# Combination weights kept by slot in DRAM and loaded during the last expert

## The diff under test

combT is kept in DRAM with the slot as the first index instead of the block, so that a partition of the load reads one contiguous run. The raw-weight buffers become one tile, `raw`, that lives on through `combine`. When the last expert's weights of a piece are split, SyncE loads a part of combT over them, five parts in all, 32 KB in each partition. The last eight blocks of the residual go to the space of `slots2T` that the last group of experts leaves, behind the second of those loads. The store of the expert before the last now stands behind these loads in SyncE's order. `combine` then loads only expert rows, takes the weights from `raw` and the residual from `early`, and its loop is written out (before, rounds 1 to 6 of 0 to 7 were a hardware loop).

```diff
+PIECES = 4
+RAW1 = DC * 2 * (HID // PIECES)
+RAW2 = HID // P // PIECES * D
+RAW = PIECES * (RAW1 + RAW2)
...
-    ct_dram = dram("combT", [NB, P, P])
+    ct_dram = dram("combT", [P, NB, P])
...
-            early = slots2T[:].rearrange("p k c b j -> p (k c b j)")[:, 0:EARLY * D].rearrange("p (g d) -> p g d", d=D)
+            early = slots2T[:].rearrange("p k c b j -> p (k c b j)").rearrange("p (g d) -> p g d", d=D)
+            ct_landed = sem(experts_ctx, "ct_landed", 16)
...
+            raw = sb(experts_ctx, "expert_raw", [P, RAW])
...
                 for j in reversed(range(JT)):
                     b = 8 * (t * JT + j)
-                    sp.dma_start(ct_dram[b:b + 8, bass.ds(d * S1, S1), :].rearrange("b s d -> b (s d)"), ct[t][:, j, :]
+                    sp.dma_start(ct_dram[bass.ds(d * S1, S1), b:b + 8, :].rearrange("s b d -> b s d"), ct[t][:, j, :]
                                  ).then_inc(ct_stored[t].sem, 16)
...
-    raw1 = [sb(ctx, f"raw1_{i}", [P, DC, 2, W]) for i in range(PIECES)]
-    raw2 = [sb(ctx, f"raw2_{i}", [P, CH, D]) for i in range(PIECES)]
+    raw1 = [raw[:, i * RAW1:(i + 1) * RAW1].rearrange("p (c g w) -> p c g w", c=DC, g=2) for i in range(PIECES)]
+    raw2 = [raw[:, PIECES * RAW1 + i * RAW2:PIECES * RAW1 + (i + 1) * RAW2].rearrange("p (c d) -> p c d", c=CH)
+            for i in range(PIECES)]
...
             over_experts(sp, body)
+
+            ct_of = ct_dram.rearrange("p b n -> p (b n)")
+            n_ct = NB * P
+            for i in range(PIECES):
+                sp.wait_ge(w1_lo.sem, w1_lo.at(NX - 1, i + 1))
+                sp.dma_start(raw[:, i * RAW1:(i + 1) * RAW1], ct_of[:, i * RAW1:(i + 1) * RAW1]).then_inc(ct_landed.sem, 16)
+                if i == 1:
+                    sp.wait_ge(xl.sem, xl.at(NX - 1, 1))
+                    sp.dma_start(early[:, EARLY:NB, :], res_dram[EARLY * P:NB * P, :].rearrange("(g p) d -> p g d", p=P)
+                                 ).then_inc(res_landed.sem, 16)
+            sp.wait_ge(w2_lo.sem, w2_lo.at(NX - 1, PIECES))
+            sp.dma_start(raw[:, PIECES * RAW1:n_ct], ct_of[:, PIECES * RAW1:n_ct]).then_inc(ct_landed.sem, 16)
             for e in (E2 - 2, E2 - 1):
                 store(NX - E2 + e, E1 - 1, e)
             sp.wait_ge(o_stored.sem, o_stored.n * NX)
-            sp.wait_ge(res_landed.sem, 16 * (EARLY // ROUND))
+            sp.wait_ge(res_landed.sem, 16 * (EARLY // ROUND + 1))
+            sp.wait_ge(ct_landed.sem, 16 * (PIECES + 1))
...
-    ct = [sb(ctx, f"c_ct{i}", [P, G, P]) for i in range(BUF)]
-    late = sb(ctx, "c_late", [P, NB - EARLY, D])
...
-    landed = [sem(ctx, f"c_landed{i}", 32) for i in range(BUF)]
+    landed = [sem(ctx, f"c_landed{i}", 16) for i in range(BUF)]
...
-        with eng.Fori(1, EARLY // ROUND) as r:
-            for i in range(BUF):
-                body(r, i)
-        for r in range(EARLY // ROUND, ROUNDS):
+        for r in range(1, ROUNDS):
             for i in range(BUF):
                 body(r, i)
...
                 sp.dma_start(o_sb[i][:], rows_of(o_dram, r, i)).then_inc(landed[i].sem, 16)
-                sp.dma_start(ct[i][:], ct_dram[bass.ds(r * ROUND + i * G, G)].rearrange("g p n -> p g n")).then_inc(landed[i].sem, 16)
-                if isinstance(r, int) and r == 0 and i == BUF - 1:
-                    sp.dma_start(late[:], res_dram[EARLY * P:NB * P, :].rearrange("(g p) d -> p g d", p=P)
-                                 ).then_inc(res_landed.sem, 16)
...
-                    pe.matmul(bank[i][g][:, 0:D], ct[i][:, g, :], o_sb[i][:, g, :], start=True, stop=True).then_inc(full.sem, 1)
+                    pe.matmul(bank[i][g][:, 0:D], raw[:, (r * ROUND + i * G + g) * P:(r * ROUND + i * G + g + 1) * P], o_sb[i][:, g, :], start=True, stop=True).then_inc(full.sem, 1)
...
-                    if isinstance(r, int) and r * ROUND >= EARLY:
-                        dve.wait_ge(res_landed.sem, 16 * (EARLY // ROUND + 1))
-                        x_of = late[:, r * ROUND + i * G + g - EARLY, :]
-                    else:
-                        x_of = early[:, bass.ds(r * ROUND + i * G + g, 1), :].rearrange("p o d -> p (o d)")
+                    x_of = early[:, bass.ds(r * ROUND + i * G + g, 1), :].rearrange("p o d -> p (o d)")
```

More of the change, by code:

```diff
@@ L117, in build @@
                 dispatch(nc, ctx, sb, ps, sem, ident, nhalf, eps, f_w_slot2, yn_dram, comb_dram, ct_dram, slots2T)
+            raw = sb(experts_ctx, "expert_raw", [P, RAW])
             with ExitStack() as ctx:
                 experts(nc, ctx, sb, ps, sem, ident, slots2T, f_w1, f_b1, f_w2, f_b2, o_dram, res_dram, early,
-                        res_landed)
+                        res_landed, raw[:], ct_dram, ct_landed)
             with ExitStack() as ctx:
-                combine(nc, ctx, sb, ps, sem, ct_dram, o_dram, res_dram, out, early, res_landed)
+                combine(nc, ctx, sb, ps, sem, o_dram, out, early, res_landed, raw[:], ct_landed)
 def setup_and_layer(nc, ctx, sb, ps, sem, free_semaphores, ident, nhalf, eps_ln, eps, x_rows, adj, wq, bq, wk, bk, wv, bv, wo, bo, w1, b1,
@@ L1405, in _, with experts @@
             over_groups(pool, body)
-def experts(nc, ctx, sb, ps, sem, ident, slots2T, w1, b1, w2, b2, o_dram, res_dram, early, res_landed):
-    PIECES = 4
+def experts(nc, ctx, sb, ps, sem, ident, slots2T, w1, b1, w2, b2, o_dram, res_dram, early, res_landed, raw, ct_dram,
+            ct_landed):
     CH = HID // P // PIECES
@@ L1475, in load @@
                     sp.wait_ge(w2_lo.sem, w2_lo.at(x - 1, i + 1))
-                sp.dma_start(raw2[i][:], w2x[bass.ds(x, 1), :, i * CH:(i + 1) * CH, :].rearrange(
+                sp.dma_start(raw2[i], w2x[bass.ds(x, 1), :, i * CH:(i + 1) * CH, :].rearrange(
                     "o p c d -> (o p) c d")).then_inc(raw2_landed[i].sem, 16)
@@ L1575, in split_w1 @@
                     act.wait_ge(u_full.sem, u_full.at(x - 1, (i + PIECES - 1) * CH))
-                nc.scalar.copy(w1s[i % 2][0][:], raw1[i][:]).then_inc(w1_hi.sem, 1)
+                nc.scalar.copy(w1s[i % 2][0][:], raw1[i]).then_inc(w1_hi.sem, 1)
             def rows_hi(x, k, e):
@@ L1624, in split_w1 @@
                 dve.wait_ge(w1_hi.sem, w1_hi.at(x, i + 1))
-                nc.vector.tensor_tensor(w1s[i % 2][1][:], raw1[i][:], w1s[i % 2][0][:].bitcast(F32), ALU.subtract).then_inc(w1_lo.sem, 1)
+                nc.vector.tensor_tensor(w1s[i % 2][1][:], raw1[i], w1s[i % 2][0][:].bitcast(F32), ALU.subtract).then_inc(w1_lo.sem, 1)
             def split_w2(x, i):
@@ L1632, in split_w2 @@
                     dve.wait_ge(down_done.sem, down_done.at(x - 1, i + 3))
-                nc.vector.tensor_copy(w2s[i % 2][0][:], raw2[i][:]).then_inc(w2_hi.sem, 1)
+                nc.vector.tensor_copy(w2s[i % 2][0][:], raw2[i]).then_inc(w2_hi.sem, 1)
             def rows_lo(x, k, e):
@@ L1689, in split_w2 @@
                 pool.wait_ge(w2_hi.sem, w2_hi.at(x, i + 1))
-                nc.gpsimd.tensor_tensor(w2s[i % 2][1][:], raw2[i][:], w2s[i % 2][0][:].bitcast(F32), ALU.subtract).then_inc(w2_lo.sem, 1)
+                nc.gpsimd.tensor_tensor(w2s[i % 2][1][:], raw2[i], w2s[i % 2][0][:].bitcast(F32), ALU.subtract).then_inc(w2_lo.sem, 1)
             def act_lo(x, i):
@@ L1704, in _, with combine @@
             over_experts(pool, body)
-def combine(nc, ctx, sb, ps, sem, ct_dram, o_dram, res_dram, out, early, res_landed):
+def combine(nc, ctx, sb, ps, sem, o_dram, out, early, res_landed, raw, ct_landed):
     G = 2
@@ L1753, in body @@
             def body(r, i):
-                pe.wait_ge(landed[i].sem, landed[i].at(r, 32))
+                pe.wait_ge(landed[i].sem, landed[i].at(r, 16))
                 for g in range(G):
```

## What the kernel has to compute

```python
disp1 = softmax(logits1, axis=2)                 # per block of 128 rows, 8*16 slots
comb1 = softmax(logits1 over all 128 slots)
slots = einsum('bGgd,bGges->bGesd', xg, disp1)
yn = l2norm(slots) * scale * gamma2
# second routing inside each group of experts: disp2, comb2 (16 slots by 4 x 4)
slots2 = einsum('bGksd,bGksem->bGkemd', yn, disp2)
u = einsum('bGkemd,kedh->bGkemh', slots2, w1) + b1      # 32 experts, 384 -> 2 x 1024
v, gate = split(u, 2, axis=-1)
o = einsum('bGkemh,kehd->bGkemd', v * gelu(gate), w2) + b2
out2 = einsum('bGkpd,bGksp->bGksd', o, comb2)
out = x + einsum('bGPd,bGgP->bGgd', out2, comb1)        # the residual rows x are added
```

## Where the time went without the edit

| | before |
|---|---|
| median of 3 runs | 3202.54 us (3198.05 to 3209.62) |
| profiled execution, its own time | 3206.89 us |
| its span | 3205.1 us |
| TensorE busy | 2945.6 us, 92% |
| VectorE busy | 1867.8 us, 58% |
| ScalarE busy | 1541.1 us, 48% |
| GpSimd busy | 1474.4 us, 46% |
| DMA moved | 320.75 MB, mean 100 GB/s |

### One profiled run, no edit

The page is one execution under the profiler, slowest core; times in us unless marked ns, Lnnn a source line. Parts: engine busy times, 40 slices in busy tenths (PEclk is TensorE's granted clock), DMA queues, the critical chain, the costliest instruction groups (busy, mean ns, idle before and its releaser), DMA issues. The chain is left out here.

```text
span 3205.1 us, 63021 instructions
## 1 busy us (share of the span) xinstructions
PE 2945.6 (92%) x21523; PEld 2821.3 (88%) x21523; DVE 1867.8 (58%) x2989; ACT 1541.1 (48%) x3982; POOL 1474.4 (46%) x1486
## 2 busy tenths in 40 slices
PE   3999999999999999999999858888799999999986
PEld 3899999999999999999999847777799999999982
DVE  4456556565655656565655525545476777777754
ACT  3354554545454554545454435455445554545430
POOL 0334444343434444343444434343276777676750
PEclk9999999999999999999999979899899999999999
DMA  4000101010100101010110123433466666666869
GB/s 125 29 24 29 39 25 44 25 44 23 42 27 25 44 25 44 25 44 23 35 34 25 34 82 107 123 104 93 147 212 203 213 199 209 205 217 206 264 224 365
DMA packets 289909, 320.75 MB, mean 100 GB/s; under 512 B 23688, under 2 KB 289416, under 8 KB 289800
## 3 DMA queue, kind: packets, MB, share of 16 engines
q1 hardware_dynamic: 281128, 307.17, 30.6%
q10 hardware_dynamic: 8704, 12.58, 1.1%
HBM read 260.97 MB, written 58.72 MB: 100 GB/s over the span
## 5 line engine op out<-in xcount | busy, mean ns | idle before, releaser
L1537 PE MATMUL u_bank<-x_in,x_w 128*128 128x256 f32 x4608 | 574.1, 283 | 5.6 <-DVE x_w L1625 5.6
L1537 PEld LDWEIGHTS u_bank<-x_in,x_w 128*128 128x128 f32 x4608 | 569.2, 192 | 5.8 <-issue 5.8
L927 POOL TENSOR_TENSOR hT_lo<-h_tmp,hT_hi 128x512 fp32r<-128x512 f32 x192 | 247.9, 1291 | 473.3 <-DVE hT_hi L815 473.3
L1694 POOL TENSOR_TENSOR x_aT<-x_act,x_aT 128x512 fp32r<-128x512 f32 x128 | 299.5, 2340 | 181.9 <-ACT x_aT L1602 181.9
L388 PE MATMUL m_bank<-yT_hi,w_hi 128*128 128x256 f32 x1152 | 339.6, 295 | 0.0
L388 PE MATMUL m_bank<-yT_lo,w_hi 128*128 128x256 f32 x1152 | 324.5, 282 | 0.0
L388 PE MATMUL m_bank<-yT_hi,w_lo 128*128 128x256 f32 x1152 | 323.7, 281 | 0.0
L1690 POOL TENSOR_TENSOR x_w<-raw,x_w 128x768 fp32r<-128x768 f32 x128 | 274.2, 2142 | 105.1 <-DVE x_w L1633 105.1
L661 ACT ACTIVATE h_tmp<-m_bank,b1c 128x256 f32<-128x256 f32 x384 | 160.8, 470 | 329.8 <-PE m_bank L388 329.4
L1593 ACT ACTIVATE x_gelu<-u_bank,x_b1T 128x256 f32<-128x256 f32 x256 | 121.9, 476 | 409.6 <-PE u_bank L1537 409.6
L1549 PE MATMUL o_bank<-x_w,x_aT 128*128 128x384 f32 x1536 | 287.8, 335 | 1.8 <-POOL x_aT L1694 1.8
(11 more groups left out here) (213 smaller groups left out, 7303.8 us busy)
## 6 DMA issues: line engine op xcount, KB each, us to landing
raw<-in_L_ffn_w_dram SPq DMA_DIRECT2D x384, 384.0 KB, 4.8
ws_raw<-in_L_ffn_w_slot_dram SPq DMA_DIRECT2D x32, 576.0 KB, 4.2
x_in<-in_x_dram SPq DMA_DIRECT2D x32, 384.0 KB, 3.4
x_res<-in_x_dram SPq DMA_DIRECT2D x32, 384.0 KB, 4.1
residual<-f_sb SPq DMA_DIRECT2D x32, 384.0 KB, 2.5
yn<-yn_sb SPq DMA_DIRECT2D x32, 384.0 KB, 2.5
d_yn<-yn SPq DMA_DIRECT2D x64, 192.0 KB
expert_out<-x_o SPq DMA_DIRECT2D x64, 192.0 KB, 3.1
```

Of the source, the lines that this page charges most:

```text
L927: nc.gpsimd.tensor_tensor(hT[i % 3][1][:], h_tmp[i % 2][:], hT[i % 3][0][:].bitcast(F32), ALU.subtract).then_inc(hl.sem, 1)
L1537: mm = pe.matmul(u_bank[n % BANKS][:, g, :], w1s[i % 2][a][:, c, g, c2 * P:(c2 + 1) * P], xT[e % 2][b][:, c, :], start=c == 0 and j == 0, ...
L1694: nc.gpsimd.tensor_tensor(aTs[i % 2][1][:], aT[i % 2][:], aTs[i % 2][0][:].bitcast(F32), ALU.subtract).then_inc(al.sem, 1)
```

## On the chip

Change in run time: -0.4%.

| | before | after |
|---|---|---|
| median | 3204.51 us (3197.99 to 3209.62, 8 runs) | 3192.39 us (3186.15 to 3199.23, 8 runs) |
| ratio, 95% interval | | 0.996 (0.9945 to 0.9975) |
| profiled execution, its span | 3206.89, 3205.1 us | 3193.55, 3191.5 us |
| combine: first load of expert rows to end of span | 3118.1 to 3205.1: 87.0 us | 3119.0 to 3191.5: 72.5 us |

The kernel is 12.1 us faster by the medians; the interval allows 8 to 18 us. The two traces differ by 13.6 us in their spans; there `combine` is 14.5 us shorter and begins 0.9 us later, so all that was gained lies in `combine`.

What follows compares the result with a forecast made beforehand. Combine was taken as bound by its DMA; 17 us for the loads removed, less 3 at its start and 0.5 in the last expert, gave about 13.5 us or slightly more: 3188 us, between 3182 and 3196.

Steps and rivals of the forecast that it cites:

- Combine is bound by its DMA: In combine's settled part: DMA engines full, share 1.08, moving 390 GB/s, while TensorE is busy 9.22 of 14 us.
- Both loads together are worth 14.8 us by bytes, 18.5 us by packet time; taken as 17: In combine: removing 5.76 MB gains 14.8 us at 390 GB/s, or 18.5 by packet time after the 1.08 overlap.
- The residual rows are worth 4 us: In combine: the late residual's 1.57 MB, counted within about 20 us for both loads, of which the weights were 16 us.
- About 3 us are lost at the beginning, where TensorE runs at half clock: At combine's start: TensorE at clock 0.57 paces transfers through its first round of products, taking about 3 us off the gain.
- The loads fit into the last expert, at a cost of 0.5 us: Last expert, DMA idle at least 10 us: last weights part needs about 3 us, a store waits behind; 0.5 us allowed.
- Stores by slot may slow dispatch: In dispatch: rows 32 KB apart; 0.5 us for each of 64 stores returns 32 us, about 3220 us; slower chance 0.04.

## Review

### Why the prediction was right

The main cause is that the 4.19 MB of combination weights left combine, the last stage, whose DMA engines were full. Moving the weights alone shortened that stage from 87.0 to 72.3 us, by 14.7 us; moving the last eight blocks of residual rows as well left it at 72.5 us. With the rows moved alone it took 84.5 us, so that the weights then gave 12.0 us. In all these kernels but the one before, the loop of combine is written out; what that gives was not tried by itself and is contained in the 14.7 us. The forecast was 3188 us, 14.5 us below the 3202.5 us known then; measured were 3192.4 us against 3204.5 us, 12.1 us less. The cause was right; that the size came out is in part luck, by two terms below that cancelled.

- *Combine is bound by its DMA.* Right. In the middle of the stage it moved 380 to 390 GB/s before and 397 GB/s after, where the packets' time came to 1.06 of the 16 engines' and TensorE was busy 27.2 of 35 us. That the stage has only four buffers was not varied; in the last expert after the change, loads into other buffers moved 398 GB/s at the same share, from 3090 to 3095 us.
- *Both loads together are worth 14.8 us by bytes, 18.5 us by packet time; taken as 17.* The weights alone come to 10.7 us by their bytes; the forecast put them at 16 us by their packets' time, which is 14.8 us if that too is divided by the overlap of 1.08. They measured 14.7 us with the residual rows still in combine and 12.0 us with them gone, so these runs do not decide between the two readings. Loading the same weights in packets of 1024 instead of 512 bytes shortened combine by 1.4 us, in one execution of each.
- *The residual rows are worth 4 us.* This is the term that was mis-sized. With the weights gone, combine took 72.3 us with these rows in it and 72.5 us without: nothing. Moved alone they shortened it by 2.5 us, in which the loop that was written out is contained.
- *About 3 us are lost at the beginning, where TensorE runs at half clock.* Right in size: with TensorE kept busy up to the first product, combine took 69.3 us instead of 72.5 us. Of this, 2.5 us are the first eight products, which took 5.17 us at a granted clock of 1.00 and 7.70 us where it began at 0.50; they also began 1.1 us sooner, as the first load landed after 3.1 us instead of 5.2 us, for a reason that is not shown. And this loss and the residual rows are one matter. The start of combine moved 4.23 MB in 14 us before and 2.86 MB after; the 1.37 MB that are missing are 3.5 us at 397 GB/s. The rows, 1.57 MB, had filled just that gap, so taking them out gained what the start then lost. The sum came out because the forecast counted both, with opposite signs.
- *The loads fit into the last expert, at a cost of 0.5 us.* They fit, at no cost that the traces show: the last rows waited 4.5 us, for TensorE, before and after, and combine began 4.4 us after the last product of the experts in both. With the weights kept by block, so that their last part comes in 512-byte packets, they waited 5.3 us, for the store behind those loads.
- *Stores by slot may slow dispatch.* No slowing shows: dispatch, from its first to its last store of the weights, took 316.2 to 316.9 us in three kernels that store by block and 314.0 to 320.4 us in five that store by slot.

The account of combine: 14.8 us for 5.76 MB at 390 GB/s, less 3.5 us at the start, plus 2.4 us for the next 46 us, in which 18.3 MB moved instead of 17.3; that is 13.7 of 14.5 us. Why the medians differ by 12.1 us and not 14.5 is not settled. What runs ahead of combine ended at 3114 to 3122 us in the eight traces, and the interval of the ratio covers both.

### What to carry to other kernels

Moving a load from a stage that its DMA engines bound to one where they stand idle was worth here at least its bytes at the settled rate of that stage (12.0 and 14.7 us for 10.7 us of bytes); the buffer it lands in must be free in time. But look at when the load runs: the one that filled a gap at the start of the stage was worth nothing (72.5 us without it, 72.3 us with it), and the gap stayed behind when it left. Where TensorE begins a stage after a pause, its half clock can pace the transfers too (here by 2.5 us), since every buffer that it frees late is a load that starts late.

### What the runs showed of the hardware

- Reads and writes in equal parts, in 1536-byte packets, moved 397 to 399 GB/s in the settled part of combine, on one core; with 512-byte packets of the weights among them 380 to 390, with 1024-byte packets 395. The Trainium skill, page "DMA: Bandwidth & Descriptors", section "Specifications", gives about 358 GB/s as the limit of HBM per core, half of what a stack gives to two cores; here, where the kernel ran on one core, the trace is above it, and the measurement decides.
- A load that stands ahead on the same queue can cost more than its bytes. The residual rows behind the first loads of combine cost 7.4 us instead of 4.0 once TensorE was kept busy: they pushed the next load to a landing of 11.1 us, TensorE paused for 6.3 us, to 3132.2 us, and its granted clock was 0.50 from 3129.6 to 3135.6 us. The Trainium skill, page "TensorE: Matmul & The Clock Gate", Part 1, says that the half clock is the default and that activity releases it; the traces agree, with 0.50 at the first product of combine after a pause and 1.00 where products had filled it.
